# Byte offsets for the experts' weight addresses in a mixture-of-experts kernel

**Trace summary.** The page is one execution under the profiler, slowest core; times in us unless marked ns, Lnnn a source line. Parts: engine busy times, 40 slices in busy tenths (PEclk is TensorE's granted clock), DMA queues, the critical chain, the costliest instruction groups (busy, mean ns, idle before and its releaser), DMA issues.

```text
span 221.6 us, 7179 instructions
## 1 busy us (share of the span) xinstructions
PE 216.1 (97%) x2735; PEld 168.4 (76%) x2736; DVE 123.7 (56%) x223; ACT 134.6 (61%) x217; POOL 107.9 (49%) x109
## 2 busy tenths in 40 slices
PE   7989999999999999999999999999999999999995
PEld 2445645554444488999999999999999999999995
DVE  4287996789899988534343443434343343434341
ACT  5253575889979977655546465555646465555650
POOL 3000444454647565665554646455554646455552
PEclk9999999999999999999999999999999999999999
DMA  6999400000000000000000010010010010010011
GB/s 204 385 432 432 207 1 3 0 0 0 4 0 0 0 4 0 3 3 4 34 20 0 3 50 3 3 50 3 3 49 3 3 50 3 4 50 0 3 50 50
DMA packets 2815, 11.73 MB, mean 53 GB/s; under 512 B 352, under 2 KB 608, under 8 KB 2400
## 3 DMA queue, kind: packets, MB, share of 16 engines
q1 hardware_dynamic: 2640, 11.01, 12.5%
q10 hardware_dynamic: 144, 0.26, 0.4%
HBM read 9.18 MB, written 2.10 MB: 51 GB/s over the span
## 4 chain that ended last, share of the span: by engine, by line
PE 95%; DVE 3%; issue 1%; POOL 0%; DVEq 0%; POOLq 0%
PE o_ps L608 9%; PE u_ps L590 7%; PE g_ps L590 7%; PE o_ps L610 6%; PE o_ps L609 6%; PE g_ps L592 6%; PE g_ps L591 6%; PE u_ps L591 6%; PE u_ps L592 6%; PE n_ps L526 4%; PE u_ps L559 3%; PE u_ps L561 3%; PE o_ps L572 3%; PE o_ps L573 3%; PE u_ps L560 3%; PE o_ps L574 3%
## 5 line engine op out<-in xcount | busy, mean ns | idle before, releaser
L256 POOL TENSOR_TENSOR h<-h 128x512 f16<-128x512 f32 x92 | 106.2, 1159 | 108.9 <-ACT h L288 58.4
L410 DVE SCALAR_TENSOR_TENSOR h<-gel,sk_factor,u_ps 128x512 f32<-128x512 f32 x64 | 47.8, 747 | 76.6 <-ACT gel L283 70.9
L283 ACT ACTIVATE gel<-g_ps,sk_gate 128x512 f32<-128x512 f32 x64 | 44.1, 689 | 58.4 <-PE g_ps L592 58.4
L288 ACT CAST h<-h 128x512 f16<-128x512 f32 x92 | 56.2, 611 | 1.7 <-DVE h L410 1.6
L590 PE MATMUL u_ps<-x,wsk 128*128 128x128 f16 x256 | 46.6, 221 | 0.0
L590 PE MATMUL g_ps<-x,wsk 128*128 128x128 f16 x256 | 46.3, 220 | 0.0
L608 PE MATMUL o_ps<-h,wsk 128*128 128x128 f16 x256 | 45.7, 218 | 0.6
L591 PE MATMUL g_ps<-x,wsk 128*128 128x128 f16 x256 | 46.2, 219 | 0.0
L591 PE MATMUL u_ps<-x,wsk 128*128 128x128 f16 x256 | 46.2, 219 | 0.0
L592 PE MATMUL g_ps<-x,wsk 128*128 128x128 f16 x256 | 46.2, 219 | 0.0
L592 PE MATMUL u_ps<-x,wsk 128*128 128x128 f16 x256 | 46.2, 219 | 0.0
(11 more groups left out here) (97 smaller groups left out, 304.0 us busy)
## 6 DMA issues: line engine op xcount, KB each, us to landing
wsk<-skills SPq DMA_DIRECT2D x3, 2048.0 KB, 16.8
outT<-xT SPq DMA_DIRECT2D x7, 256.0 KB, 2.0
xT<-xT SPq DMA_DIRECT2D x2, 768.0 KB, 7.2
wsh<-shared SPq DMA_DIRECT2D x3, 256.0 KB, 3.8
xT<-xT ACTq DMA_DIRECT2D x1, 256.0 KB, 3.5
xT<-xT SPq DMA_DIRECT2D x1, 256.0 KB, 5.1
outT<-xT SPq DMA_DIRECT2D x1, 192.0 KB, 2.6
outT<-xT SPq DMA_DIRECT2D x1, 64.0 KB, 1.6
```

The costliest lines, as they stand in the source:

```text
L256: nc.gpsimd.tensor_tensor(hidden_lo(t), hidden_full(t), hidden_hi(t), ALU.subtract).then_inc(lo_ok, 1)
L283: nc.scalar.activation(gel[:, t % NG, :], g_ps[t % 2][:, :], ACT.Gelu_apprx_tanh, scale=scale).then_inc(gelu_ok, 1)
L288: nc.scalar.copy(hidden_hi(t), hidden_full(t)).then_inc(hi_ok, 1)
L410: nc.vector.scalar_tensor_tensor(out=h32[:, t % N32, :], in0=gel[:, t % NG, :], scalar=factor, in1=u_ps[t % 2][:, :], op0=ALU.mult, op1=AL ...
```

**Timings so far.**

| what | value |
|---|---|
| time, median of 3 runs | 223.24 us (222.85 to 223.29) |
| the profiled execution's own time | 223.53 us |
| its span | 221.6 us |
| PE busy | 216.1 us, 97% |
| PEld (weight loads, they overlap PE) | 168.4 us, 76% |
| ACT, DVE, POOL busy | 134.6, 123.7, 107.9 us |
| granted TensorE clock | 9 tenths or more in every slice |
| chain that ended last | PE 95%, DVE 3%, issue 1% |
| instructions in the span | 7179 |

**Computes.**

```python
rw = jax.nn.softmax(router_logits, axis=-1)
w, sel = jax.lax.top_k(rw, 2)
w = w / w.sum(axis=-1, keepdims=True)
dense_w = jnp.zeros((B, E)).at[jnp.arange(B)[:, None], sel].add(w)
# mlp(x, g, u, d) = (gelu(x @ g) * (x @ u)) @ d
out = sum(dense_w[:, e, None, None] * mlp(x, gate[e], up[e], down[e]) for e in range(E))
out = out + mlp(x, shared_gate, shared_up, shared_down)
return x + out
```

**Change tried.** The expert's offset is kept in bytes (expert times 1024, not times 512). The weights' tile is viewed as bytes, the slice is taken at a byte offset, and the result is viewed as float16 again.

```diff
+        wsk_bytes = wsk[:, :].bitcast(mybir.dt.uint8)
...
-            def weights(e512, kind, part, c):
-                return wsk[:, bass.ds(e512 + ((2 * kind + part) * E * I + c * P), P)]
+            def weights(at, kind, part, c):
+
+                return wsk_bytes[:, bass.ds(at + 2 * ((2 * kind + part) * E * I + c * P), 2 * P)].bitcast(F16)
...
-            def columns(e):
-                a = e * I
+            def offset(e):
+                a = e * (2 * I)
                 pe.lower_val(a)
                 return a
```

More of the change, by code:

```diff
@@ L576, in down_shared, with half_skill @@
                     last.then_inc(group_done, 1)
-            def weights(e512, kind, part, c):
-                return wsk[:, bass.ds(e512 + ((2 * kind + part) * E * I + c * P), P)]
-            def half_skill(t, kind, e512):
+            def weights(at, kind, part, c):
+                return wsk_bytes[:, bass.ds(at + 2 * ((2 * kind + part) * E * I + c * P), 2 * P)].bitcast(F16)
+            def half_skill(t, kind, at):
                 b = (t - SH) // TOP_K
                 xh, xl = x2[:, b, 0, :], x2[:, b, 1, :]
-                w_hi, w_lo = ([weights(e512, kind, part, c) for c in range(C)] for part in range(2))
+                w_hi, w_lo = ([weights(at, kind, part, c) for c in range(C)] for part in range(2))
                 for ap in w_hi + w_lo:
@@ L593, in half_skill, with down_skill @@
                 last.then_inc((g_ready, u_ready)[kind], 1)
-            def down_skill(t, e512):
+            def down_skill(t, at):
                 b, k = divmod(t - SH, TOP_K)
                 out = o_ps[b % 2][:, 0:S]
-                w_hi, w_lo = ([weights(e512, DOWN, part, c) for c in range(C)] for part in range(2))
+                w_hi, w_lo = ([weights(at, DOWN, part, c) for c in range(C)] for part in range(2))
                 for ap in w_hi + w_lo:
@@ L690, in masked @@
                 return e
-            def columns(e):
-                a = e * I
+            def offset(e):
+                a = e * (2 * I)
                 pe.lower_val(a)
                 return a
-            e512 = {SH: columns(masked(shifted(SH)))}
+            at = {SH: offset(masked(shifted(SH)))}
             for t in range(SH, STEPS):
@@ L704, in _ @@
                     ahead = shifted(t + 1)
-                half_skill(t, GATE, e512[t])
+                half_skill(t, GATE, at[t])
                 if more:
                     ahead = masked(ahead)
-                half_skill(t, UP, e512[t])
+                half_skill(t, UP, at[t])
                 if more:
-                    e512[t + 1] = columns(ahead)
+                    at[t + 1] = offset(ahead)
                 if t - LAG < SH:
@@ L715, in _ @@
                         pe.wait_ge(sk_lo_ok, 3 * E // EG)
-                    down_skill(t - LAG, e512[t - LAG])
+                    down_skill(t - LAG, at[t - LAG])
             for t in range(STEPS - LAG, STEPS):
-                down_skill(t, e512[t])
+                down_skill(t, at[t])
 def kernel(x, cond_8, L0_cond_skill_gate, L0_cond_skill_up, L0_cond_skill_down, L0_cond_shared_gate,
```

**Forecast.** The prediction took TensorE to bound the routed stage, with gaps from its sequencer's address arithmetic. Removing all 9.2 us would give 214.0 us; 1.3 us staying makes 215.3 us, 8 times in 10 between 213.6 and 219.5 us.

**Effect.** The kernel now needs 3.9% less time.

| | before | after |
|---|---|---|
| time, median of 5 runs | 223.24 us (222.85 to 223.38) | 214.20 us (213.99 to 215.19) |
| the profiled execution's own time | 223.53 us | 215.19 us |
| its span | 221.6 us | 213.3 us |
| instructions in the span | 7179 | 6740 |

The ratio is 0.9612, 95% interval 0.9593 to 0.9631: 3.9% faster. The chosen experts' 64 steps begin at 78.01 us before and 78.28 us after, and the last matmul starts at 219.07 and 210.75 us. So this stage fell from 141.06 to 132.47 us, by 8.6 us. The spans of the two profiled executions differ by 8.3 us and the medians of five runs by 9.0 us, mainly because the profiled execution of the kernel after is the longest of its five.

What follows compares the result with a forecast made beforehand.

Steps and rivals of the forecast that it cites:

- What bounds the kernel: Routed stage, steps 32 to 95: TensorE sets the pace; ScalarE's gelu waits for it 58 times, 55.7 us in all.
- What the change gives: Gaps at the routed stage's block boundaries: 0.144 us a step, over 64 steps 9.2 us; all gone would give 214.0 us.
- What stays: Block boundaries and first steps: an estimated 1.3 us remains for semaphore waits needing other engines' results, leaving 215.3 us.
- Nearly all is won: Routed steps' address sums: nine operations in place of 25, almost two thirds gone, so nearly all of 9.2 us is won.
- the place's own arithmetic: Block boundaries, 0.11 and 0.18 us: TensorE's sequencer works through address arithmetic while the matmuls queued ahead run out.
- The strongest way to the other side: Block boundaries: semaphore waits make the gaps, fewer sums bring nothing, byte view costs an extra operation; 225 us, slower 0.04.
- An extra operation on the path of each address: Part of the strongest way to the other side: the byte view adds one operation to each address; 225 us.

**Why the prediction was right, and which step of it was off.**

The main cause of the measured outcome: in a step with three blocks of narrow matmuls, TensorE's sequencer (the part that reads its instructions and does the register operations itself) needed 2.166 us for its register operations, waits and matmuls, read from 100 to 200 us, and the matmuls themselves only 2.010 us. The byte form of the addresses took register operations away until the matmuls were the limit: 60.2 ns from start to start became 55.8 ns, 0.151 us in the mean of 57 steps, and the kernel fell from 223.24 to 214.20 us. That the sums were the lever is shown by undoing most of the change: with the byte form for only four of a step's 24 addresses the kernel took 214.50 us against 222.81 us. That the limit is the sequencer and no other engine is shown by the opposite test: two waits more in each step of the kernel before, on a semaphore that had long reached its value, took 234.37 us against 222.81 us. And the sequencer's own records add up to what was measured: with these two waits in place, one fused and one single register instruction less made a step 0.226 us shorter, and where such instructions follow one another in the trace they take 0.13 and 0.10 us.

- What bounds the kernel: TensorE, by "ScalarE waits for it" and by gaps at the block boundaries with nothing but "issue" ahead of them. Right. After the change ScalarE still waits for TensorE, 47.3 us in all.
- What the change gives: the lost time of a step, at most 9.2 us, so 214.0 us if all goes. Close, and partly by luck: the routed stage won 8.6 us and the medians differ by 9.0 us. The loss was counted for 64 steps, and only 57 gained. In six the third block is made of three matmuls of 512 columns, 0.22 us each, and a step took 1.99 us already before. The loss of the others was put at 0.144 us and is 0.151 us. The prediction took 59.5 ns from a count of 336 matmuls in 20 us, which holds some that began before the stretch; from 100 to 200 us the starts are 60.2 ns apart. Its 55.5 ns inside a block came from two starts given to 0.01 us; over a long stretch it is 55.8 ns.
- What stays: 1.3 us for the waits at the boundaries and the first steps, which made 215.3 us of 214.0 us. This is the step that failed. It was an estimate with no row behind it, and nothing that could be measured stayed: after the change every boundary is 0.06 us wide, like the inside of a block, and a kernel with no register sums at all took 214.21 us. The price of a met wait is real, 0.10 us for each of two that were added as instructions of their own, but it is paid from the sequencer's time, which runs ahead of the array as long as the step's total stays under the matmuls'.
- Nearly all is won since two thirds of the operations go. The conclusion was right and the reason too weak: eight of the 47 operations would have done. These eight, and the two instructions that went with them, were worth 0.226 us where the sequencer was the limit, more than the 0.156 us that were lost in a step from 100 to 200 us. The other 39 operations and five instructions bought slack.
- The gaps were read as the place's own arithmetic outlasting the matmuls queued ahead of it. In part: with gate and up in the byte form and the down block as it was, the kernel took 214.51 us, and the gap ahead of the down block went from 0.18 us in the step shown to 0.06 us with all its 25 operations in place. A gap opens where the lead runs out, which is not where the work is that used it up.
- The strongest way to the other side, gaps made by the semaphore waits: wrong as it stood, since every wait is still there, but not empty. Waits that are instructions of their own draw on the same budget as the sums. The kernel before has only one such wait in every second step, and its other waits stand on weight loads. Whether those cost the sequencer anything was not tried. An extra operation on the path of each address did not come about: there is one in place of three.

The Trainium skill's page "Advanced Engine Details and Errata", section "Sequencer Loop", says that engine instructions are pushed into a queue and that control instructions are executed by the sequencer's own code. The runs agree with that: sums that were left ahead of the down block cost nothing once the other blocks had fewer. The Trainium skill's page "TensorE: Matmul & The Clock Gate", section "Wait — 56ns, not 53.3ns?", puts back-to-back matmuls of 128 columns at 55.6 ns at the full clock and says that the sequencer's code has no part in it. The traces have 55.8 ns, and the same with and without register sums.

**What to carry to other kernels.**

Where many small matmuls follow one another, compare the distance of their starts over a long stretch with that inside a run without register work. Take it from the first and the last start and not from a count in a window. If it is larger while no engine is waited for, count the sequencer's instructions over the whole period, not at the boundary where the gap shows: here 0.23 us for one fused and one single register instruction was more than the 0.16 us a step that were lost. Once the sequencer's total is below the matmuls', stop: 39 further operations saved changed no time. In this kernel a slice at a register's offset took one operation in place of three once the constant and the tile's start were added in the same unit as the register.

**What the runs showed of the hardware that was not expected.**

- A wait on TensorE that was already met and stood as an instruction of its own cost 0.10 us where its sequencer was the limit (2.166 to 2.367 us a step with two more), and nothing in the pace where it was not (55.8 ns a matmul with nine more waits in a step, which made 5.5 instructions).
- The same two waits and eight sums could be set off against each other: 234.37 us with the waits, 221.80 us with the waits and without those sums, 214.50 us with neither.
- A register instruction costs more than its record. In the kernel with nine more waits, fused instructions with records of 42, 51 and 74 ns are followed by the sequencer's next instruction 100, 109 and 132 ns after their start: some 58 ns each beyond the record, however many operations are in it.
- With nine more waits the kernel's time was 215.01 us (214.51 to 215.17) although its pace and its routed stage were unchanged; the kernel after ranged from 213.99 to 215.19 us. Where the difference of the medians lies stays open.
